# A four-layer hybrid on one Trainium2 core: the last expert layer's routing and scatter move inside the causal attention, and ACT copies turned inputs and values out of PSUM

**Trace summary.** How to read it: one execution, slowest core, us unless ns; L and a number is a source line. 1 busy time by engine, 2 the same in 40 slices (tenths; PEclk the granted TensorE clock), 3 DMA queues, 4 the chain that set the end, 5 groups by cost and what they waited for, 6 DMA issues and landing times. The chain is left out here.

```text
span 1588.5 us, 31046 instructions
## 1 busy us (share of the span) xinstructions
PE 1155.0 (73%) x9416; PEld 919.0 (58%) x9416; DVE 830.2 (52%) x2572; ACT 665.1 (42%) x1430; POOL 595.4 (37%) x832
## 2 busy tenths in 40 slices
PE   4539786888879664238999996488999750079992
PEld 3439452545557661026999996256666450069991
DVE  5654796634677545015555553556555350056774
ACT  2323573644555432015666663124444330045651
POOL 5500341155655324730244443111222217746660
PEclk9759998998999766559999998579999755589995
DMA  2139201000000071100111111200000021112225
GB/s 71 39 75 184 46 27 35 16 13 9 9 4 2 2 303 52 52 28 14 36 47 48 48 46 41 74 27 2 1 2 2 5 116 53 52 49 62 63 61 165
DMA packets 91154, 78.76 MB, mean 50 GB/s; under 512 B 21808, under 2 KB 84016, under 8 KB 89776
## 3 DMA queue, kind: packets, MB, share of 16 engines
q1 hardware_dynamic: 81072, 56.98, 13.9%
q0 software_dynamic: 9984, 20.53, 3.9%
HBM read 44.29 MB, written 33.18 MB: 49 GB/s over the span
## 5 line engine op out<-in xcount | busy, mean ns | idle before, releaser
L1787 POOL DMA_INDIRECT ys_scratch<-m_yout,m_xin x152 | 162.2, 1067 | 245.5 <-DVE m_yout L1889 193.5
L1821 PE MATMUL m_eps_up<-m_ext,m_w_up 128*128 128x128 f32 x1856 | 240.2, 280 | 0.9 <-DVE m_w_up L1868 0.8
L1821 PEld LDWEIGHTS m_eps_up<-m_ext,m_w_up 128*128 128x128 f32 x1856 | 224.3, 195 | 3.7 <-issue 1.3
L1831 PE MATMUL m_eps_y<-m_w_down,m_ht 128*128 128x128 f32 x1216 | 161.2, 276 | 0.6 <-DVE m_ht L1881 0.5
L1629 POOL DMA_INDIRECT xs_scratch<-m_xn,m_slot x128 | 123.8, 967 | 94.5 <-issue 38.4
L1842 ACT ACTIVATE m_w_up<-m_up 128x512 f32 x152 | 95.7, 630 | 141.0 <-PEq L1600 91.5
L1831 PEld LDWEIGHTS m_eps_y<-m_w_down,m_ht 128*128 128x128 f32 x1216 | 148.6, 193 | 1.0 <-DVE m_ht L1881 0.7
L2085 POOL TENSOR_SCALAR_AFFINE_SELECT c_e<-c_e 128x256 f32<-128x256 f32 x128 | 49.4, 410 | 202.7 <-ACT c_e L2118 202.7
L1811 PE MATMUL m_eps_x<-ident,m_xin 128*128 128x128 f32 x152 | 44.0, 289 | 103.8 <-DMA m_xin<-xs_scratch 102.8
L1293 POOL TENSOR_TENSOR a_z<-a_y,a_peak 128x16 f32<-128x16 f32 (+31 forms) x64 | 67.7, 1058 | 105.3 <-DVE a_peak L1204 93.7
L2176 DVE TENSOR_REDUCE c_peak<-c_ps_s 128x2 f32<-128x256 f32 (+1 forms) x128 | 65.4, 554 | 72.7 <-PE c_ps_s L2298 72.7
(11 more groups left out here) (326 smaller groups left out, 2554.2 us busy)
## 6 DMA issues: line engine op xcount, KB each, us to landing
xs_scratch<-empty SPq DMA_DIRECT2D x20, 516.0 KB, 11.4
m_xin<-xs_scratch SPq DMA_DIRECT2D x152, 64.5 KB, 1.8
m_y<-ys_scratch SPq DMA_DIRECT2D x22, 256.0 KB, 5.2
m_up<-in_m_gate SPq DMA_DIRECT2D x2, 2048.0 KB, 14.2
m_up<-in_m_up SPq DMA_DIRECT2D x2, 2048.0 KB, 18.6
m_down<-in_m_down SPq DMA_DIRECT2D x2, 2048.0 KB, 23.3
a_q_in<-q_scratch SPq DMA_DIRECT2D x80, 32.0 KB, 1.7
c_rows<-ys_scratch SPq DMA_DIRECT2D x10, 256.0 KB
```

The lines of the kernel that those rows point to most:

```text
L1787: pool.indirect_dma_start(ys_dram, bass.IndirectOffsetOnAxis(xin[:, u, C:C + 1].bitcast(U32), 0), yout[:, u, :], None).then_inc(stored[u], 16)
L1821: last = pe.matmul(ps[u % 2][:, k * P:(k + 1) * P], w[:, u % 2, k * P:(k + 1) * P], xt[:, u % 2, :], start=True, stop=True)
L1831: last = pe.matmul(ps_y[u % 2][:, 0:C], ht[:, u % 2, k, :], w_down[:, u % 4, k, :], start=(k == 0), stop=(k == KC - 1))
```

**Old kernel.**

- median of 3 runs: 1587.54 us (1586.53 to 1589.31)
- the profiled execution's own time: 1590.38 us
- its span, first to last instruction: 1588.5 us
- busy: PE, DVE, ACT, POOL: 73%, 52%, 42%, 37%
- causal attention, first score to last add: 1014.7 to 1267.5 us
- route, m3: 1268.5 to 1308 us
- dispatch, m3, to the experts' first load: 1308 to 1397.3 us
- experts, m3, to their last store: 1397.3 to 1553.4 us

**Task.**

```python
t = t + _L2_ffn_ref(_ln_t(t), ...)      # 16 experts, top 2, and a shared one ("m2" in the kernel)
t = t + _L3_attn_ref(_ln_t(t), ...)     # causal attention per image, 256 tokens, 8 heads of 16
t = t + _L3_ffn_ref(_ln_t(t), ...)      # 8 experts, top 2 ("m3" in the kernel)
# the last one, before its experts:
logits = x_flat @ W_router              # 4096 x 8
topk_p, topk_i = jax.lax.top_k(softmax(logits), 2)
# each expert: y = relu(x @ W1[e] + b1[e]) @ W2[e] + b2[e], weighted and added
```

**Modification.**

`route` and `dispatch` are no longer called for m3. Their work is spread over the steps of `causal_attention`, each part some steps behind:

- For image `b`, DVE aggregates the statistics at step `b + 4` (`spread3`), POOL takes the power -0.5 (`invert`), DVE makes the shift, ACT normalizes at `b + 5` (`norm3`), PE turns the two tiles into `ps_x` (`turn3`), ACT copies them out, and PE computes 8 logits a token at `b + 6` (`logits_of`) into the unused end of a bank of `ps_s`.
- Images go in lots of two (the last two alone). A lot's top 2 is chosen by small DVE steps at the step of its last logits (`choose`, `join`), PE counts ranks one step later (`rank_of`, five matmuls with 128x128 weights), DVE makes slots (`take_rank`, `slots`), and POOL sends image `b`'s four scatters at step `b + 9`.
- Each expert has a region of its own in DRAM, since the totals aren't known while tokens are sent. SP fills up each region's end from spare rows, with eight DMAs after the last total, and in `experts` SP looks up the row of every tile in a table (`value_load` of `row_of`) before it loads it.
- m3's weights are loaded during the attention. The second DRAM area isn't filled with empty rows any more, except 16 tiles of spare ones.
- `x_out` and `v_copy` move from DVE to ACT. PE's, ACT's and DVE's step orders are rewritten: each `score(i, u)` is followed by the `rescore` of the unit before, `project` goes behind the last of them, `project_o` into the next step, and one more wait goes ahead of `score` (`unread`: logits and ranks in `ps_s` must have been read).

The diff, cut to its core:

```diff
 
 
...
                     sp.wait_ge(stored[u], 16 // XR * (j - u))
-                sp.dma_start(xin[:, u, :], xs_dram[bass.ds(j * P, P), :]).then_inc(loaded[u], 16)
+                if m.swiglu:
+                    row = j * P
+                else:
+                    row = sp.value_load(m.row_of[0:1, bass.ds(j, 1)], min_val=0, max_val=xs_dram.shape[0] - P)
+                sp.dma_start(xin[:, u, :], xs_dram[bass.ds(row, P), :]).then_inc(loaded[u], 16)
...
+LOTS = [(b, 2) for b in range(0, B - 2, 2)] + [(B - 2, 1), (B - 1, 1)]
+ENDING = {first + count - 1: lot for lot, (first, count) in enumerate(LOTS)}
...
+            sp.dma_start(w3[:], router).then_inc(router_in, 16)
+            load_experts(sp, nxt, *loads)
+            sp.wait_ge(pads_ready, 1)
+            for e_no in range(E):
+                at = sp.value_load(pad_at[0:1, e_no:e_no + 1], min_val=0, max_val=xs_dram.shape[0] - P)
+                spare = xs_dram.shape[0] - (SPARE - E - e_no) * P
+                sp.dma_start(xs_dram[bass.ds(at, P), :], xs_dram[spare:spare + P, :]).then_inc(pads_in, 16)
+            sp.wait_ge(pads_in, 16 * E)
...
+            def send(b, first, end):
+                if first == 0:
+                    pool.wait_ge(slot_ready, lot_of(b) + 1)
+                    pool.wait_ge(copied3, b + 1)
+                for n in range(2 * TOPK * b + first, 2 * TOPK * b + end):
+                    j, k = divmod(n, TOPK)
+                    pool.indirect_dma_start(xs_dram, bass.IndirectOffsetOnAxis(nxt.slot[:, j, k:k + 1], 0),
+                                            xn3[k][:, j, :], None).then_inc(sent[n % 4], 16)
+
+            for i in range(-2, B + 10):
+                before, last_but_one = 0 <= i - 1 < B, 0 <= i - 2 < B
+                leaving = 0 <= i - 9 < B
+                if last_but_one:
+                    cut_off(i - 2, 3)
+                if before:
+                    cut_off(i - 1, 0)
+                if leaving:
+                    send(i - 9, 0, 1)
+                if before:
+                    cut_off(i - 1, 1)
+                if 0 <= i - 4 < B:
+                    invert(i - 4)
+                if leaving:
+                    send(i - 9, 1, 3)
+                if before:
+                    cut_off(i - 1, 2)
+                if leaving:
+                    send(i - 9, 3, 4)
+                if 0 <= i - 5 < B:
+                    copy_rows(i - 5)
+            for k in range(4):
+                pool.wait_ge(sent[k], 16 * NT * TOPK // 4)
...
+            def x_out(b):
+                act.wait_ge(turned, b + 1)
+                if b >= 2:
+                    act.wait_ge(v_done, b - 1)
+                act.activation(xt[:, b % 2, :], ps_x[:, 0:T], ACT.Copy).then_inc(xt_ready, 1)
+
+            def v_copy(b):
+                act.wait_ge(v_done, b + 1)
+                if b >= 3:
+                    act.wait_ge(weighed, 2 * (b - 2))
+                act.activation(vx[:, b % 3].rearrange("p a b c -> p (a b) c")[:, :, 0:HD],
+                               ps_x[:, 0:2 * C].rearrange("p (a d) -> p a d", d=HD), ACT.Copy).then_inc(v_out, 1)
...
+            for i in range(-2, B + 6):
+                before, last_but_one = 0 <= i - 1 < B, 0 <= i - 2 < B
                 if i == LATE_AT + 1:
                     late_norm.root(act)
-                if 0 <= i - 2 < B:
+                if last_but_one:
+                    exp(i - 2, 3)
+                if before:
+                    exp(i - 1, 0)
+                if 0 <= i + 1 < B:
+                    x_out(i + 1)
+                if 0 <= i - 5 < B:
+                    norm3(i - 5)
+                if last_but_one:
                     drain(i - 2)
-                if 0 <= i - 1 < B:
-                    exp(i - 1, 0)
+                if before:
                     exp(i - 1, 1)
+                if 0 <= i + 2 < B:
+                    norm(i + 2)
+                if 0 <= i - 5 < B:
+                    xt3_copy(i - 5)
+                if before:
+                    exp(i - 1, 2)
...
+                    v_copy(i + 1)
+                if last_but_one:
                     ot_copy(i - 2)
-                if 0 <= i - 1 < B:
-                    exp(i - 1, 3)
+            act.wait_ge(gap_ready, 1)
+            act.activation(gap[:], gap[:], ACT.Exp).then_inc(gap_exped, 1)
...
+            def then(ins):
+                ins.then_inc(step3, 1)
+                steps[0] += 1
+                dve.wait_ge(step3, steps[0])
...
+                    src = logits
+                else:
+                    then(dve.scalar_tensor_tensor(rest[:, 0:n, :], pick[:, lot % 2, 0:n, 0, :], -1e30, logits, ALU.mult, ALU.add))
+                    src = rest[:, 0:n, :]
+                then(dve.tensor_reduce(nxt.peak[:, k, tiles], src, AX.X, ALU.max))
+                then(dve.tensor_tensor(same[:, 0:n, :], src, nxt.peak[:, k, tiles, None].to_broadcast([P, n, E]), ALU.is_equal))
+                then(dve.tensor_tensor(low[:, 0:n, :], same[:, 0:n, :], orders, ALU.mult))
+                then(dve.tensor_reduce(idx[:, k, 0:n], low[:, 0:n, :], AX.X, ALU.min))
+                then(dve.tensor_tensor(pick[:, lot % 2, 0:n, k, :], orders, idx[:, k, 0:n, None].to_broadcast([P, n, E]), ALU.is_equal))
+
...
+            for i in range(-2, B + 8):
+                lot, ranking = ENDING.get(i - 6), ENDING.get(i - 7)
                 if 0 <= i < B:
                     top_of(i, 0)
+                if 0 <= i - 6 < B:
+                    lg_copy(i - 6)
                 if 0 <= i - 1 < B:
                     lower(i - 1)
                 if 0 <= i - 3 < B:
@@ -2228,24 +2470,37 @@
                     top_of(i, 1)
                 if i == LATE_AT + 1:
                     late_norm.finish(dve)
-                if 0 <= i + 1 < B:
-                    x_out(i + 1)
+                if 0 <= i - 4 < B:
+                    spread3(i - 4)
+                if lot is not None:
+                    choose(lot, 0)
+                if 0 <= i < B:
+                    top_of(i, 2)
+                if ranking is not None:
+                    take_rank(ranking)
                 if 0 <= i - 2 < B:
                     o_norm(i - 2)
+                if lot is not None:
+                    choose(lot, 1)
                 if 0 <= i < B:
-                    top_of(i, 2)
+                    top_of(i, 3)
+                if lot is not None:
+                    join(lot)
+                if ranking is not None:
+                    slots(ranking)
+                if 0 <= i - 4 < B:
+                    shift_of(i - 4)
                 if 0 <= i - 3 < B:
                     count(i - 3)
-                if 0 <= i + 1 < B:
-                    v_copy(i + 1)
-                if 0 <= i < B:
-                    top_of(i, 3)
                 if 0 <= i + 1 <= LATE_AT + 1:
                     for n in range(LATE // (LATE_AT + 2) * (i + 1), LATE // (LATE_AT + 2) * (i + 2)):
                         take_late(n)
                 if i == LATE_AT:
                     dve.wait_ge(late_counted, LATE)
                     late_norm.collect(dve)
+            dve.tensor_tensor(gap[:], nxt.peak[:, 1, :], nxt.peak[:, 0, :], ALU.subtract).then_inc(gap_ready, 1)
+            tables()
+            weights()
...
+            def rank_of(lot, units):
+                n = 2 * LOTS[lot][1]
+                chosen = both[:, lot % 2]
+                pe.wait_ge(both_ready, 2 * lot + 1)
+                pe.wait_ge(peaked, 2 * units)
+                unread()
+                pe.matmul(ps_s[:, 1, SPAN:SPAN + n * E], triangle[:], chosen[:, 0:n, :].rearrange("p j e -> p (j e)"),
+                          start=True, stop=False)
+                pe.matmul(ps_s[:, 1, SPAN:SPAN + n * E], ones[:], so_far[:, lot % 2, None, :].to_broadcast([P, n, E]),
+                          start=False, stop=False)
+                for j in range(n - 1):
+                    last = pe.matmul(ps_s[:, 1, SPAN + (j + 1) * E:SPAN + n * E], ones[:],
+                                     chosen[:, j, None, :].to_broadcast([P, n - 1 - j, E]), start=False, stop=(j == n - 2))
+                last.then_inc(ranked, 1)
+                written["ranks"] += 1
...
+            for i in range(-2, B + 8):
                 now, before, last_but_one = 0 <= i < B, 0 <= i - 1 < B, 0 <= i - 2 < B
+                if i == 6:
+                    pe.wait_ge(router_in, 16)
+                    pe.wait_ge(const3, CONSTS3 + 1)
+                if 0 <= i - 6 < B:
+                    logits_of(i - 6, UN * min(i, B))
                 if now:
                     score(i, 0)
+                if last_but_one:
+                    rescore(i - 2, 3)
+                if 0 <= i - 3 < B:
+                    project_o(i - 3)
                 if before:
                     turn_peak(i - 1)
+                if now:
+                    score(i, 1)
+                if before:
+                    rescore(i - 1, 0)
+                if 0 <= i + 1 < B:
+                    turn_x(i + 1)
```

(24 more changed lines are left out.)

351 lines of the change are left out of this document (264 added, 87 removed).

**Effect.** Run time went down by 5.2%.

| | before | changed |
|---|---|---|
| median | 1587.47 us | 1505.86 us (1502.30 to 1509.94, 4 runs) |
| ratio, 95% interval | | 0.9476 (0.9441 to 0.9512) |
| profiled execution, span | 1588.5 us | 1501.2 us |

The change makes the kernel 5.2% faster, 81.6 us by the medians. The prediction said 1512. The profiled execution was one of the shorter ones, so its span differs from the one before by somewhat more, 87.3 us.

The account below looks back on a forecast made before the run. POOL alone bounds `dispatch`, PE the attention from image 6 on; earlier images are mixed. -86.2 + 14.1 + 1.5 - 6 = -76.6 gives 1513.8 us profiled, 1511 median, stated as 1512; range 1496 to 1542.

Parts of the forecast that it names:

- The likeliest case: Whole kernel: the forecast as summed, 1512 us, own range 1496 to 1527, chance 0.60.
- the hole: Between the last cut and the experts' first transpose: 138.7 us shrinks to 52.5, a gain of 86.2.
- this holds if POOL sets the end: End of the hole: its size assumes POOL's chain ends last; SP's chain within some 3 us, up to 15 more.
- the tail isn't POOL's: Rival at the hole's end: the chain to SP's last pad sets it, +15, 1527 us; chance 0.13.
- Images 6 to 14: Steady attention images: five of 14.1 and four of 15.4 us, 132.1 against 118.0, so +14.1.
- but then another loop closes: Steady images: with four pairs, scores can't follow each other faster than 2.75 us, through DVE's maxima; image 14.1.
- by PE's own work the image would be 13.0: Steady images: 13.11 us less 1.49 freed by pairing score and rescore, plus 1.36 of routing work on PE.
- Images 0 to 5: Early attention images: DVE no longer waits for `v_copy` ahead of `take_late`; ends 0 and 15, taken as -6.
- the norms' statistics and the half-speed clock stay: Early images: the reason given for taking less than half of the possible gain, -6.
- Image 15 and the last cut: End of the attention: image 15, and the last cut coming 1 us later behind a scatter, +1.5.
- 0.4 and an issue of 0.46 fit: Experts' loads on SP: a row look-up and an issue fit in a tile's 2.05 us, so it costs nothing.
- DVE and POOL hindering each other: Rival in the attention: they hinder each other or small steps don't fit, 17 to 20 us, 1532; chance 0.12.

Follow-up runs that it names:

- the run with the late norm: Changed kernel with SP's look-up ahead of the wait and the late tiles' statistics behind image 4's first maxima, lower and add: 1488.84 us, ratio 0.9400.
- the run with the late `o_norm`: Kernel before with both copies on ACT and PE's and ACT's new order, DVE's `o_norm` left ahead of the third maxima: 1576.54 us, ratio 0.9928.

**Why the prediction held, and where its terms were off.**

The likeliest case came true, in its own range: 1512 forecast, 1505.86 measured. The sum was -76.6, the spans differ by -87.3. Its terms were off by more than that, in both directions: two came out 23 us better than forecast, three 15 worse, and one, 3 better, is chance. What holds is the main term, the hole, within 6%. That the total came within 0.4% is in part luck.

- **The hole, -86.2 forecast, -81.1 measured.** POOL behind the last cut was 43.0 forecast and 45.4 measured: 32 scatters with their idle time 40.3, as forecast; `pow` 0.73 each, where the sum had 0.2 like any small step, 1.6 more; a few tenths in several steps. The rest, 2.7 us, is the failed half of a step: "this holds if POOL sets the end". SP does, by the pads. They began 52.4 us behind image 15's last score start, some 6 later than the 45 and three small steps that I counted, and 14.9 ahead of POOL's end; but then took 22.5 us for what I had at 8 to 12, since POOL was scattering beside them. My rival "the tail isn't POOL's" is the mechanism, at a fifth of its price.
- **Images 6 to 14, +14.1 forecast, +2.9 measured, a miss of 11.2.** The step that failed is "but then another loop closes". I took 2.75 a link from a lone score of the kernel before. The loop does close, but sooner: the links were 2.60, 2.64 and 2.55; the first and the third end in a wait for DVE, 0.15 and 0.33, the second is PE's own work, and the copy of the logits adds nothing to the first. Part of the 2.75 was a misreading: I took weight loads for the heads of the scores, and the mask matmuls of that link stand at 1157.65 and 1160.30, 2.65 apart. I took `turn_o` as waiting 0.39 for `v_copy`; it waits 0, though `project` and `weigh` in front of it take 3.16 and not 2.95. I had `turn_o` and logits at 0.37 + 0.44; they take 0.65 from start to start of the next mask. My line "by PE's own work the image would be 13.0" was the better estimate of the mean, 13.43, by errors that cancel: pairing freed 1.2 of PE's work and not 1.49, the routing cost 0.98 and not 1.36, and 0.55 of waiting for DVE wasn't in that line. The pattern was right: images with and without ranks alternate, 1.2 apart, where I had 1.3.
- **Images 0 to 5, -6 forecast, -17.9 measured, the largest miss, 11.9.** I named one mechanism (DVE no longer waits for `v_copy` ahead of `take_late`) and a bound of -15, and then took less than half because "the norms' statistics and the half-speed clock stay". That is the step that failed. PE's idle time fell by only 4.0 us, from 15.5 to 11.5; its busy time fell by 13.9, from 88.1 to 74.2, with the four pairs and with a granted clock of 0.88 for 0.80. Pairing is worth 1.2 of busy time an image later on, some 7 us here by an estimate, and the clock is the other half. What raised the clock in these images wasn't tested apart, except in image 4 by the run with the late norm. The run with the copies back on DVE shows that pairing and copies only work together here.
- **Image 15 and the last cut, +1.5 forecast, +5.5 measured.** From image 15's last score start to the end of the last cut it is 22.0 us now, and was 16.4. I had priced a scatter ahead of the cut. PE had more to do there, since `rescore(15, 3)` stands one step later, behind ranks, turns and logits, and did it at a lower clock. The window from there to the last cut's end in the changed kernel:

```profile
1226.00:1247.90 21.90, 20.14 (x146) 14.76 (x146) 7.65 (x36) 8.12 (x15) 14.78 (x27) 0.65 0.07 22
```

The same stretch in the kernel before, with its clock:

```profile
1244.00:1260.40 16.40, 13.95 (x126) 9.28 (x126) 3.81 (x11) 6.24 (x9) 5.21 (x14) 0.80 0.01 1
```

- **The experts, 0 forecast, +6.3 measured** (from first transpose to last store). I asked whether SP's throughput allows a look-up and an issue in 2.05 us a tile, and it does. The question was in which loop the look-up lies. In place of "0.4 and an issue of 0.46 fit": eight buffers, a store that must land before the next load, and a look-up between the two. Of the 6.3, 5.7 go when the look-up is moved. My own price for it was from POOL. SP's own rows of loads without a wait between them say more. Before:

```profile
1397.71 2.32 SPq L1778 DMA_DIRECT2D m_xin<-xs_scratch  x5
```

And in the changed kernel:

```profile
1304.69 6.89 SPq L1773 DMA_DIRECT2D m_xin<-xs_scratch  x7
```

  Five loads are 2.32 us there, seven are 6.89 here. Less the last one's own 0.43 and 0.33, that is 0.47 and 1.09 from start to start, so 0.62 for a look-up.

  The Trainium skill ("DMA: Bandwidth & Descriptors", "Latency and other measured facts") has a `tensor_load` at no less than about 600 ns. The trace agrees, at 0.62, and the rule was nearer than the 0.4 that I took.
- **Ahead of the attention, 0 forecast, -3.0 measured.** This isn't the fill stores. 1.8 us of it are there at 80 us, before any of them, and in kernels with the same 12 stores the attention's first score stands anywhere from 1009.7 to 1016.3. In the three kernels that have the stage of the kernel before it stands at 1011.7 to 1013.1, too. It is chance, of one execution each.
- **The rivals.** DVE and POOL hindering each other: by about a tenth of a us in two small steps, which PE doesn't feel; `choose`'s first half took 1.25 us in image 9, as priced. The clock: it stayed at 1.00 in images 6 to 14 with PE idle for 5.0 of 120.9 us, and even in the run with the late `o_norm`, idle for 15.9 of 123.2. The scatters overlapped as the order said. The slower rival's mechanism, SP's look-up, was real, and 6 us in size.

  The Trainium skill ("SBUF — State Buffer", "Summary: rules for kernel authors") has a DVE step with two SBUF inputs and a GpSimd step that reads SBUF exclude each other. The trace agrees: in the first half of `choose` line 2398's step meets one of POOL's cuts in all five images and takes 0.32 us, and in the second half, where it meets none, 0.19 in all four. With the small steps doubled, two of the added ones met a cut and took 0.33, and the 41 others of the attention's images 0.19, beside scatters too. The images' length doesn't show it, since DVE had 0.38 to spare.

**What to carry to other kernels.**

Ask of a cheap instruction not only whether its engine has time for it, but which loop it lies in: behind a wait that closes a ring of buffers a look-up is added to every turn of the ring (here 0.62 us for eight tiles, 5.7 in all), ahead of the wait it costs nothing that could be told, and moving it is two lines. When an engine must wait for a late result and holds other work of its own behind that wait (here DVE, late rows behind `v_copy`), moving the wait to another engine and moving the late step can be one change: each alone gave 6 us or none, together 18. An estimate of a new schedule that is made of the old one's lone steps (a score by itself) misses what pairs cost, and should be checked against the sum of the busiest engine's own work. Split a gain into idle and busy time of the limiting engine before you name its cause: in the early images most of it was busy time, at a higher clock. At the end of a stage count every queue's last instruction, since the slowest need not be the busiest.

**What the runs showed of the hardware.**

- A DRAM to DRAM copy of 64.5 KB, issued by SP with the look-up of its address, takes 1.3 us of SP apart from POOL's indirect scatters and 3.6 to 5.8 us beside them.
- A single long wait of PE can cost more than its length: with 2.63 us in one piece, of 3.05 in the image, the granted clock fell to 0.50 for 6.8 us and the image took 18.5 us; with 2.84 in three pieces it stayed at 1.00 and the image took 14.7.
- `pow` of two numbers a partition takes POOL 0.73 us, a plain add 0.24.
- A DVE step on 32 numbers a partition with two inputs in SBUF takes 0.32 us when it meets one of POOL's affine selects, and 0.19 otherwise.
- A stage with the same code ahead of it starts up to 6.6 us apart in different executions, which is as much as several of these edits give.
